# An attention and expert layer on one core: TensorE's attention program written out, and work of ScalarE put in another order

**Trace summary.** One profiled execution on the slowest core, in us unless ns is written; L12 is line 12 of the kernel. 1 busy time (PEld: TensorE's weight loads), 2 busy tenths in 40 slices (PEclk: granted clock), 3 DMA queues, 4 the chain that ended last, 5 costly groups with the idle time before them and its releaser, 6 DMA issues.

```text
span 1489.8 us, 39579 instructions
## 1 busy us (share of the span) xinstructions
PE 1238.2 (83%) x14456; PEld 1130.5 (76%) x14457; DVE 949.7 (64%) x2408; ACT 424.4 (28%) x725; POOL 584.3 (39%) x694
## 2 busy tenths in 40 slices
PE   5988898798789789779979453999999999999930
PEld 4876886687677678668868353999999999999930
DVE  5888889778788698698797744333333333333336
ACT  2443332323323323323423112222222222222200
POOL 3441545444453452543444204013414414415735
PEclk9999998899899989889889766999999999999965
DMA  5210030030120110210200322121221211213328
GB/s 185 91 48 2 2 112 12 2 121 1 52 72 2 62 62 2 80 43 2 80 30 3 106 99 75 36 94 35 100 71 58 100 65 63 98 38 102 117 87 255
DMA packets 70213, 99.23 MB, mean 67 GB/s; under 512 B 6544, under 2 KB 62496, under 8 KB 68816
## 3 DMA queue, kind: packets, MB, share of 16 engines
q1 hardware_dynamic: 51472, 58.25, 12.3%
q0 software_dynamic: 8256, 29.76, 5.9%
q10 hardware_dynamic: 10368, 9.44, 1.8%
HBM read 60.55 MB, written 36.88 MB: 65 GB/s over the span
## 4 chain that ended last, share of the span: by engine, by line
PE 59%; DVE 28%; issue 6%; POOL 4%; ACT 1%; DMA 1%; POOLq 0%; DVEq 0%; ACTq 0%; SPq 0%
PE pM L1109 11%; PE pA L1096 9%; PE pS L1096 9%; PE pY L960 5%; PE pA L876 5%; DVE AT L1229 5%; PE pA L893 4%; PE pM L996 4%; PE pY L1120 3%; DVE AT L1232 2%; DVE big L1256 2%; DVE den L1254 2%; DVE sm L1212 2%; PE pS L898 2%; PE pM L986 2%
## 5 line engine op out<-in xcount | busy, mean ns | idle before, releaser
L876 PE MATMUL pA<-hT_h,big 128*128 128x512 f32 x512 | 177.3, 418 | 20.1 <-issue 16.0
L1564 DVE TENSOR_TENSOR YT<-pS,YT 128x704 f32<-128x704 f32 x72 | 64.2, 892 | 200.6 <-ACT YT L818 200.6
L674 ACT ACTIVATE work<-pA 128x512 f32<-128x512 f32 x224 | 130.1, 592 | 202.0 <-PE pA L876 178.5
L1109 PE MATMUL pM<-big,hT_h 128*128 x864 | 160.4, 286 | 6.1 <-issue 4.1
L1096 PE MATMUL pA<-big,hC_h 128*128 x576 | 147.4, 338 | 1.1 <-DVE hC_l L1551 1.1
L1109 PEld LDWEIGHTS pM<-big,hT_h 128*128 128x128 f32 x864 | 134.9, 189 | 12.2 <-issue 10.1
L1096 PE MATMUL pS<-big,hC_h 128*128 x576 | 139.4, 324 | 0.0
L876 PEld LDWEIGHTS pA<-hT_h,big 128*128 128x128 f32 x512 | 101.1, 198 | 46.8 <-issue 20.0
L1229 DVE STREAM_TRANSPOSE AT<-sm 32x256 f32<-32x256 f32 x256 | 111.2, 434 | 26.5 <-PE pY L960 20.2
L1109 PE MATMUL pM<-big,hT_l 128*128 x432 | 121.4, 281 | 0.0
L694 ACT ACTIVATE sm<-sm 128x128 f32<-128x128 f32 (+1 forms) x128 | 45.4, 362 | 259.8 <-DVE sm L1212 259.6
(11 more groups left out here) (213 smaller groups left out, 3010.1 us busy)
## 6 DMA issues: line engine op xcount, KB each, us to landing
expert_rows<-zrow SPq DMA_DIRECT2D x8, 1152.0 KB
YT<-dispatched_rows SPq DMA_DIRECT2D x72, 128.0 KB, 2.1
expert_rows<-YT ACTq DMA_DIRECT2D x72, 128.0 KB, 1.7
work<-w POOLq DMA_DIRECT2D x6, 1408.0 KB, 7.2
x_sb<-x SPq DMA_DIRECT2D x8, 512.0 KB, 6.9
xr<-x SPq DMA_DIRECT2D x8, 512.0 KB, 4.6
rows<-mod_rows SPq DMA_DIRECT2D x8, 512.0 KB, 5.3
x_after_attention<-x SPq DMA_DIRECT2D x8, 512.0 KB, 3.3
```

The costliest lines, as they stand in the source:

```text
L674: nc.scalar.activation(dst, src, ACT.Copy).then_inc(s_pe, 1)
L876: last = mm(pA[:, (KD + 7 * g + i) % 2, :], still, moving, start=(k == 0 and m == 0), stop=(k == KD - 1 and m == 2))
L1109: last = mm(pXY[:, 1, 0:D], still, moving, start=(c == 0 and m == 0), stop=(c == FC - 1 and m == 2))
L1564: v.tensor_tensor(hh[:, :, :], p13[1][:, :, 0:FF // 2], gg[:, :, :], ALU.mult).then_inc(s_mu, 1)
```

**Starting point.**

- time, median of 3 runs: 1490.55 us
- lowest, highest: 1490.29, 5190.33 us
- profiled execution: span from first to last instruction: 1489.8 us
- profiled execution: its own time: not recorded apart from the span
- TensorE matmul busy: 1238.2 us (83%)
- TensorE weight load busy: 1130.5 us (76%)
- VectorE busy: 949.7 us (64%)
- ScalarE busy: 424.4 us (28%)
- GpSimd busy: 584.3 us (39%)
- chain that ended last, by engine: PE 59%, DVE 28%, issue 6%, POOL 4%
- mean granted TensorE clock: 0.909 of full speed

**Computes.**

```python
for lvl, (ql, kl, vl) in enumerate(qkvs):   # five levels, each half as long
    S = einsum(q block, k block)            # blocks of 16
    A = exp(S - S.max(-1)); y = A @ v; Av = A.sum(-1)
    Ysum += repeat(y); Asum += repeat(Av)
out = (Ysum / (Asum + EPS)) @ w_out.T + b_out
x = x + ga * out
h = layernorm(x) * (1 + cb) + sb
x = x + gb * experts(h)                     # top 2 of 8, GELU(h w1) * (h v1) @ w2
```

**Modification.**

- TensorE's attention program is ten bodies one after the other in place of two, a loop and three; the other engines keep their loops.
- VectorE's copy of the reciprocals into the high part of the denominators (`den_h`) becomes a copy on ScalarE (`high_reciprocals`), in group 1 behind the evacuation of the last V buffer and ahead of that group's level-0 exponentials.
- In the last group ScalarE evacuates all V buffers and the next batch's inputs (`evac_x`) first, and the level-0 exponentials after them.
- ScalarE's copy of the pooled inputs (`hC_h`) moves up behind the second evacuation of group 0; VectorE's subtraction for them (`split_pooled`) moves from the start of a batch into the last group of the batch before, ahead of the level-1 weights.

```diff
@@ -711,6 +711,13 @@
                     act.wait_ge(s_op, 2 * b + half)
                 copy(YN_h[:, :, :], YT[:, :, half * SEQ // 2:(half + 1) * SEQ // 2], s_yh)
 
+            def high_reciprocals(b):
+
+                act.wait_ge(s_rd, b + 1)
+                if isinstance(b, int) and b == 0:
+                    act.wait_ge(s_wol, 2)
+                copy(den_h[0:HEADS, :], den[:, :], s_dh)
+
             act.wait_ge(s_mod, 2)
             evac_x(0)
             def high_wqkv(g):
@@ -731,6 +738,9 @@
                 for i in range(4):
                     dst = (qT if i < 2 else kT)[:, i % 2, :]
                     evac(dst, pA[:, (KD + 7 * g + i) % 2, :], job(b, g, i))
+                    if g == 0 and i == 1:
+                        act.wait_ge(s_hp, 8 * b + 8)
+                        copy(hC_h[:, :, :], hC[:, :, :], s_hch)
                 if some(step):
                     exps(step - 1, 1, 0)
                     exps(step - 1, 1, 1)
@@ -741,17 +751,18 @@
 
                 if some(2 * step - 2):
                     act.wait_ge(s_y, 2 * step - 2)
-                if g == 0:
-
-                    act.wait_ge(s_hp, 8 * b + 8)
-                    copy(hC_h[:, :, :], hC[:, :, :], s_hch)
                 for i in range(3):
                     evac(V[:, g % 2, 2 * i:2 * i + 2, :].rearrange("p u n -> p (u n)"),
                          pA[:, (KD + 7 * g + 4 + i) % 2, :], job(b, g, 4 + i))
                     if i == 0 and g == 2:
                         results(b, 0)
 
-                    if i == (1 if g == GROUPS - 1 else 0):
+                    if g == 1 and tail(b):
+                        if i == 2:
+                            high_reciprocals(b - 1)
+                            exps(step, 0, 0)
+                            exps(step, 0, 1)
+                    elif i == 0 and g < GROUPS - 1:
                         exps(step, 0, 0)
                         exps(step, 0, 1)
 
@@ -762,8 +773,13 @@
                         if g == 0 and isinstance(b, int) and b == 0:
                             high_wqkv(2)
                             high_wqkv(3)
-                        if g == GROUPS - 1 and following(b):
-                            evac_x(b + 1)
+                        if g == GROUPS - 1:
+                            if following(b):
+                                evac_x(b + 1)
+                            exps(b * GROUPS + g, 0, 0)
+                            exps(b * GROUPS + g, 0, 1)
+                    elif g == 1 and tail(b):
+                        high_reciprocals(b - 1)
                     elif g == 0 and tail(b):
                         exps(BATCH * GROUPS - 1, 1, 0)
                         exps(BATCH * GROUPS - 1, 1, 1)
@@ -1063,7 +1079,8 @@
                     if head(b):
                         pooled_scores(b, g)
 
-            over_batches(pe, body)
+            for b in range(BATCH + 2):
+                body(b)
 
 
             pe.wait_ge(s_tab, NTAB)
@@ -1253,7 +1270,6 @@
                 dve.wait_ge(s_dn, n)
                 v.reciprocal(den[:, :], den[:, :]).then_inc(s_rd, 1)
                 dve.wait_ge(s_rd, b + 1)
-                v.tensor_copy(den_h[0:HEADS, :], den[:, :]).then_inc(s_dh, 1)
                 dve.wait_ge(s_dh, b + 1)
                 v.tensor_tensor(den_l[0:HEADS, :], den[:, :], f32(den_h)[0:HEADS, :], ALU.subtract).then_inc(s_dl, 1)
 
@@ -1426,7 +1442,7 @@
             def body(b):
                 if tail(b):
                     keep_sums(b - 1)
-                if head(b):
+                if isinstance(b, int) and b == 0:
                     split_pooled(b)
                 if late(b):
                     choose(b - 2)
@@ -1473,6 +1489,8 @@
                                 modulate_last(b - 1)
                     if head(b):
                         exponents(b, g, 1)
+                        if g == GROUPS - 1 and following(b):
+                            split_pooled(b + 1)
                         weights(b, g, 1)
 
             over_batches(dve, body)
```

**Estimate beforehand.** Attention was taken as bound by TensorE and VectorE taking turns. Terms 16 + 7 + 21 + 10 = 54 us gave 1437 us, taken as 1442 us because VectorE becomes the limit sooner; range 1418 to 1466 us.

**After the run.** Run time went down by 3.1%.

The kernel takes 1443.25 us at the median of 4 runs (1441.6 to 1447.79) against 1490.72 us before: 0.9685 of the time, 95% interval 0.9658 to 0.9712, or 47.5 us less. One run of the kernel before, at 5190.33 us, is left out of the comparison. Attention gains it all: the first multiply of the experts starts at 916.9 us of the trace before and at 869.4 us of the trace after, and what follows lasts 572.9 and 571.2 us.

What follows compares the result with a forecast made beforehand.

Steps and rivals of the forecast that it cites:

- The loop edges: TensorE's attention loop: written out, four pauses of 16 us and about 7 us of slower multiplies behind them should go.
- The inputs' transposes: Transposes of the next inputs wait 18.3 us for ScalarE; with evacuation first most goes, counted as 10 us.
- the hiding: Part of the gain at the next inputs' transposes is hidden behind VectorE, so 10 us counted of 18.3 us waited.
- The copy of the reciprocals: Denominators' cast, 4.59 us at VectorE's median, takes about 0.6 us on ScalarE; about 21 us gained over seven batches.
- this price: Moving the denominators' cast gains 3 us for each of seven batches, as the subtraction left on VectorE may meet GpSimd.
- The sum: Attention part: 16 + 7 + 21 + 10 = 54 us gained, giving 1437 us.
- the 5 us that were taken off for VectorE as the next limit: VectorE, already at 80%, becomes the limit sooner, so 1442 us was taken in place of 1437 us.
- The other side: Attention: cast's time moves to VectorE's next operation, written-out program pauses as often; some 10 us, 1480 us; within 2%: 0.12.

**Why the prediction was right in its sum and wrong in two of its terms.**

The main cause of the 47.5 us is two things in nearly equal parts, and they add up: TensorE, its attention program written out, no longer pauses at the four edges of the loop, and its transposes of the next batch's inputs no longer wait for ScalarE. With TensorE's loop put back alone the kernel took 1463.5 us, 20.3 above the 1443.25 of the whole change; with ScalarE's old order in the last group put back alone it took 1468.46 us, 25.2 above. Together that is 45.5 us. With the copy of the reciprocals put back on VectorE (1443.06 us), or the copy and subtraction of the pooled inputs at their old places (1440.69 us), nothing changed that the runs can tell.

*The loop edges: counted 23 us, measured 20 to 22.* The prediction took four pauses of 16.0 us in all and about 7 us of slower multiplies behind them. In the trace before, the four pauses hold 15.7 us (the rest of the 16.0 lies elsewhere) and the 24 multiplies behind each of them take 7.6 us more in all than the 5.86 at the loop's entry. Written out alone in the kernel before, the program took 1467.75 us, 22.3 less. This term was right in mechanism and size. The trace before points to what TensorE waited for: in the pause from 398.85 to 403.74 us the profile has nothing that it waited for, the DMA engines were 6% busy, and two blocks of 16 KB on an instruction queue began at 399.4 and 400.3 us. In each of the other three pauses one such block came, and in all four TensorE went on 1.6 to 1.8 us after the last one had landed. The Trainium skill, "Runtime: NRT & Kernel Launch", section "Instruction fetch mechanics", says that a taken branch to a place outside the fetched window has to load it before execution goes on; the trace agrees, with 3.4 to 4.9 us for each jump back of this long body. At the loop's entry, where there is no jump, the pause was not there.

*The inputs' transposes: counted 10 us, measured 25.* The prediction said that the transposes of the next batch's inputs wait 18.3 us for ScalarE, that most of this goes, and that "part of it is hidden behind VectorE". The step that failed is the hiding. Next to nothing was hidden: TensorE's wait stood ahead of the next batch's first multiply, and it had a second price. With the old order put back, behind a wait of 2.87 us the stretch of the 48 products that follow took 5.3 us at a granted clock of 0.51, the lower level of 1.2 GHz; with the change it takes 2.7 us at 1.00, the level of 2.4 GHz. The prediction had counted slower multiplies behind the loop's pauses but not behind this wait. (Not every such wait had that price: in the kernel before, the products behind two of seven, of 2.42 and 2.91 us, ran at full speed.) In the profiled execution with the old order the waits came to 21.2 us in seven batches, against 1.75 in that of the whole change, and the products behind six of them took 11.3 us longer in all. That is 30.8 us, where these two executions differ by 30.2; by the medians of the runs the old order costs 25.2.

*The copy of the reciprocals: counted 21 us, measured none.* The prediction moved this cast from VectorE to ScalarE and counted a gain of 3 us in each of seven batches. The step that failed is this price, which left the rest of VectorE's work nearly as it was. The cast did fall from 4.59 us at the median to 0.63, but the subtraction behind it on VectorE rose from 0.98 us to 4.13 at the median, since it met the same operations of GpSimd. The prediction had named this ("may still meet GpSimd") and yet counted only about 1 us a batch for it (4.59 less 0.6 less the 3 that it took as gain). That GpSimd is the reason was shown by holding its addition to the residual input until the subtraction was done: the subtraction fell to 0.68 us in all eight batches and the time to 1428.39 us, 14.9 below. So most of the gain that was forecast for the cast was there to be had, but by GpSimd's order of work and not by the cast's engine alone. Whether the addition held, with the cast left on VectorE, gives as much was not run. The Trainium skill, "SBUF — State Buffer", section "SBUF: two separate sides", says that of a VectorE operation with two inputs in SBUF and a GpSimd operation that reads SBUF the one that starts first gets a shared pair of ports for its whole instruction, while the other waits. The trace agrees that VectorE's operation waits, and shows more: it waited through three operations of GpSimd (2.35, 1.05 and 1.04 us), not through one.

*The sum.* 23 + 21 + 10 made 54 us; 20 to 22, none and 25 make 45 to 47 of the 47.5 that came. That the forecast of 1442 us was met so closely is luck: one term was 21 us too large and another 15 too small, and the 5 us that were taken off for VectorE as the next limit, which no run tested by itself, made up for most of what was left.

*The other side.* The strongest way to a small gain was said to be that the cast's time only moves to the next VectorE operation, and that the written-out program pauses as often for its instructions as the loop did. The first half came, the second hardly: the trace after has two stalls in the written-out program, 3.49 and 2.08 us, against four pauses of 15.7 us in all.

**What to carry to other kernels.**

A wait of TensorE costs twice where the clock falls in it (here 2.87 us of waiting and 2.6 us of slower products behind it), so price the work behind it at the granted clock of that stretch, too; and look whether a wait lies ahead of the first work of the next round, where here next to nothing hid it. Before an operation is moved off an engine because it is slow, compare its least and its median time: here they lay eleven times apart (0.415 and 4.59 us), the cause was what the operation stood beside, and the next operation on that engine inherited the wait. A long loop body that is run few times can be worth writing out (here 20 to 22 us for five rounds), and one run with only that undone tells how much.

**What the runs showed of the hardware.**

- VectorE didn't get its turn at the end of the one GpSimd operation that ran when it came: the subtraction that started at 416.68 us ended at 420.82, after three operations of GpSimd that followed each other without a gap (2.35, 1.05 and 1.04 us), and by itself it takes 0.68. The cast of the kernel before lasted 4.58 us beside the same three, and 0.415 at its least.
- Straight-line code seems to wait for its instructions as well. In the trace after, TensorE stood 3.49 us inside a projection while the DMA engines were 91 to 98% busy; the block of instructions that came in that stretch began at 390.4 us, and TensorE went on 1.6 us after it had landed, as at the loop's edges. At another place it stood 2.08 us. With GpSimd's addition held, the stalls at the same two places were of 3.32 and 3.12 us. Why other batches with the same transfers show no such stall wasn't tried.
- The pauses at the loop's edges weren't of one size: 15.7 us over four in the kernel before, 20.2 us with only the loop put back. Three of the eight had one block of 16 KB on the instruction queue in them and lasted 3.4 to 3.7 us; five had two and lasted 4.9 to 5.4 us. What decides between one block and two wasn't tried.
